# Gathering each run of 256 sorted edges once, and pairing runs with node blocks by tables

### Which function is being tuned?

```python
def _L0_gnn_ref(x, edge_index, W, b):
    h = jnp.einsum('nd,od->no', x, W) + b
    row, col = (edge_index[0], edge_index[1])
    msgs = h[col]
    return jax.ops.segment_sum(msgs, row, num_segments=h.shape[0])
...
    # _L0_ffn_ref, router: src, dst are its own edges plus self loops
    h = (x_flat @ W_gat).reshape(M, HEADS, NUM_EXPERTS)
    a_src = (h * att_src).sum(-1)
    a_dst = (h * att_dst).sum(-1)
    e = jax.nn.leaky_relu(a_src[src] + a_dst[dst], negative_slope=0.2)
    e_max = jax.ops.segment_max(e, dst, num_segments=M)
    ee = jnp.exp(e - e_max[dst])
    denom = jax.ops.segment_sum(ee, dst, num_segments=M)
    alpha = ee / (denom[dst] + 1e-16)
    agg = jax.ops.segment_sum(h[src] * alpha[:, :, None], dst, num_segments=M) ...
    scores = _layernorm(agg, ln_gamma, ln_beta).reshape(M, HEADS, NUM_EXPERTS).mean(1)
    # the two best of four experts, softmax over the two, out = sum of gate * expert
...
    edge_index = jnp.stack([src, dst])
    x = x + _L0_gnn_ref(_layernorm(x, axis=-1), edge_index, L0_gnn_W, L0_gnn_b)
    x = x + _L0_ffn_ref(_layernorm(x, axis=-1)[None], ...)[0]
```

### Which lines change?

- A window is 256 consecutive edges of the sorted chunk, whatever blocks they touch; each is gathered once: 250 + 532 = 782 windows. A step pairs a window with a block: 298 + 580 = 878 steps. A window stays in its slot of the ring of 8 until its last step is done.
- The sorted keys are turned once more at the end, so that they lie by columns; their nodes and indices stay in SBUF (no pairs in DRAM). GpSimd gathers straight from them.
- Tables give for each step the window to wait for and its slot (two register reads on TensorE), the place of its target nodes (a register read on ScalarE, which copies two columns for VectorE's spread, 8 steps ahead), and its block (VectorE, as before); for each window SyncE reads the number of steps after which it is free, counts the landed windows for TensorE and the free slots for GpSimd.
- GpSimd's, VectorE's and TensorE's steps are all written out; before, GpSimd and SyncE ran loops.
- ScalarE takes over VectorE's copy in each turn of the second and third sort.
- The histogram leaves ScalarE and the step loop: VectorE makes 32 columns at once by comparing, after each of 33 blocks of the router's stage, and TensorE multiplies them there; the segment ends come before the last three blocks.

```diff
+    ROWS_RING = 16
+    RELEASE = 5
+    C_WINS = [-(-e // G) for e in C_E]
+    C_STEPS = [w + NB - 1 for w in C_WINS]
...
-    C_STEPS = [-(-((e + NB * (G - 1)) // G) // RING) * RING for e in C_E]
...
 # SyncE
-            def load_step(i, j, first):
-                if not first:
-                    sp.wait_ge(step_done, i * RING + j + 1 - RING)
-                at = sp.value_load(step_tab[0:1, 0, bass.ds(i * RING + j, 1)], min_val=0, max_val=P * sum(C_W) - G)
-                sp.dma_start(idx_slot[:, j, :, :], pairs_d[bass.ds(at, G), :].rearrange("(p t) w -> p t w", p=P)).then_inc(idx_in[j], 16)
+            def note_window(i, j):
+                sp.wait_ge(rows_in[j], 32 * i + 32)
+                sp.sem_inc(landed, 1)
+
+            def free_window(w):
+                steps = sp.value_load(free_tab[0:1, bass.ds(w, 1)], min_val=1, max_val=STEPS)
+                sp.wait_ge(step_done, steps)
+                sp.sem_inc(slot_free, 1)
...
 # GpSimd
-            def gather_step(i, j, first):
-                pool.wait_ge(idx_in[j], 16 * i + 16)
-                if not first:
-                    pool.wait_ge(step_done, i * RING + j + 1 - RING)
-                pool.sem_inc(gathers_begun, 1)
-                for t in range(WIN):
-                    nc.gpsimd.indirect_dma_start(
-                        gathered[:, j, t, :], None, h_d[:, :],
-                        bass.IndirectOffsetOnAxis(ap=idx_slot[:, j, t, 1:2].bitcast(I32), axis=0)).then_inc(rows_in[j], 16)
+            for c in range(CHUNKS):
+                pool.wait_ge(tiles_ready, c + 1)
+                for w in range(C_WINS[c]):
+                    n = WIN_FROM[c] + w
+                    if n >= RING:
+                        pool.wait_ge(slot_free, n - RING + 1)
+                    for t in range(WIN):
+                        at = WIN * w + t
+                        nc.gpsimd.indirect_dma_start(
+                            gathered[:, n % RING, t, :], None, h_d[:, :],
+                            bass.IndirectOffsetOnAxis(ap=tile_cols[c][:, at:at + 1], axis=0)).then_inc(rows_in[n % RING], 16)
...
 # ScalarE
-            def digit(q):
-                if q >= HQ:
-                    act.wait_ge(digit_done, q + 1 - HQ)
-                nc.scalar.activation(oh_hi[:, q % HQ, :], digit_axis[:, 0:64], ACT.Sign, bias=dig_hi[:, q:q + 1])
-                nc.scalar.activation(oh_lo[:, q % HQ, :], digit_axis[:, :], ACT.Sign, bias=dig_lo[:, q:q + 1]).then_inc(digit_ready, 1)
+            def rows_of_step(k):
+                if k == STEP_FROM[1]:
+                    act.wait_ge(tab_ready, 2)
+                if k >= ROWS_RING:
+                    act.wait_ge(onehot_ready, k - ROWS_RING + 1)
+                at = act.value_load(row_tab[0:1, k:k + 1], min_val=0, max_val=ROWS_AT[1] + C_W[1] - WIN)
+                nc.scalar.activation(step_rows[:, k % ROWS_RING, :], edge_rows[:, bass.ds(at, WIN)], ACT.Copy).then_inc(rows_ready, 1)
...
 # TensorE
-            def step(i, j, first):
-                pe.wait_ge(onehot_ready, i * RING + j + 1)
-                pe.wait_ge(rows_in[j], 32 * i + 32)
-                if not (first and j < PRING):
-                    pe.wait_ge(step_added, i * RING + j + 1 - PRING)
+            def step(k):
+                if k == STEP_FROM[1]:
+                    pe.wait_ge(tab_ready, 2)
+                windows = pe.value_load(wait_tab[0:1, k:k + 1], min_val=1, max_val=WINS)
+                slot = pe.value_load(ring_tab[0:1, k:k + 1], min_val=0, max_val=(RING - 1) * WIN * DX)
+                pe.wait_ge(onehot_ready, k + 1)
+                if k >= PRING:
+                    pe.wait_ge(step_added, k + 1 - PRING)
+                pe.wait_ge(landed, windows)
                 for t in range(WIN):
-                    last = nc.tensor.matmul(ps_step[j % PRING], onehot[:, j, t, :], gathered[:, j, t, :],
+                    last = nc.tensor.matmul(ps_step[k % PRING], onehot[:, k % RING, t, :], flat[:, bass.ds(slot + t * DX, DX)],
                                             start=(t == 0), stop=(t == WIN - 1))
                 last.then_inc(step_done, 1)
...
+            def digits(k):
+                pe.wait_ge(digit_ready, k + 1)
+                for q in range(HD):
+                    last = nc.tensor.matmul(ps_hist, oh_lo[:, q, :], oh_hi[:, q, :], start=False, stop=False)
+                last.then_inc(digit_done, 1)
...
 # VectorE
-            def spread(i, j, first):
-                dve.wait_ge(idx_in[j], 16 * i + 16)
-                if not first:
-                    dve.wait_ge(step_done, i * RING + j + 1 - RING)
-                V.scalar_tensor_tensor(out=onehot[:, j, :, :], in0=iota_c[:, :].unsqueeze(1).to_broadcast([P, WIN, P]),
-                                       scalar=block_base[:, bass.ds(i * RING + j, 1)],
-                                       in1=idx_slot[:, j, :, 0].unsqueeze(2).to_broadcast([P, WIN, P]),
+            def spread(k):
+                dve.wait_ge(rows_ready, k + 1)
+                if k >= RING:
+                    dve.wait_ge(step_done, k + 1 - RING)
+                V.scalar_tensor_tensor(out=onehot[:, k % RING, :, :], in0=iota_c[:, :].unsqueeze(1).to_broadcast([P, WIN, P]),
+                                       scalar=block_base[:, k:k + 1],
+                                       in1=step_rows[:, k % ROWS_RING, :].unsqueeze(2).to_broadcast([P, WIN, P]),
                                        op0=ALU.add, op1=ALU.is_equal).then_inc(onehot_ready, 1)
...
+            def digits(k):
+                dve.wait_ge(digit_done, k)
+                some = lambda a, w: a[:, bass.ds(k * HD, HD)].unsqueeze(2).to_broadcast([P, HD, w])
+                axis = lambda w: iota_c[:, 0:w].unsqueeze(1).to_broadcast([P, HD, w])
+                V.tensor_tensor(oh_hi[:, :, :], axis(64), some(dig_hi, 64), ALU.is_ge)
+                V.tensor_tensor(oh_lo[:, :, :], axis(P), some(dig_lo, P), ALU.is_ge).then_inc(digit_ready, 1)
...
             with dve.Fori(0, NCH - 1) as i:
                 for g in range(GG):
                     router_block(i, g, True)
+                    digits(i * GG + g)
```

More of the change, by code:

```diff
@@ L17, with sort_plan @@
 NEG = -3.0e38
-def sort_plan(width):
+def sort_plan(width, by_column):
     steps, cur = [], 0
@@ L64, in sort_plan @@
             add("low", 1 << j, False)
+    if by_column:
+        add("turn", "F")
     return steps, cur
 FIRST_W, SECOND_W, ROUTE_W = 512, 1088, 1088
-PLANS = {"first": sort_plan(FIRST_W), "second": sort_plan(SECOND_W), "route": sort_plan(ROUTE_W)}
+PLANS = {"first": sort_plan(FIRST_W, True), "second": sort_plan(SECOND_W, True), "route": sort_plan(ROUTE_W, False)}
 WIDTHS = {"first": FIRST_W, "second": SECOND_W, "route": ROUTE_W}
@@ L101, in gnn_ffn_kernel @@
     PRING = 4
-    C_STEPS = [-(-((e + NB * (G - 1)) // G) // RING) * RING for e in C_E]
[L103 to L108, removed]
+    ROWS_RING = 16
+    RELEASE = 5
+    C_WINS = [-(-e // G) for e in C_E]
+    C_STEPS = [w + NB - 1 for w in C_WINS]
+    WIN_FROM, STEP_FROM = (0, C_WINS[0]), (0, C_STEPS[0])
+    WINS, STEPS = sum(C_WINS), sum(C_STEPS)
+    halves = lambda n: [(0, n)] if n <= 300 else [(0, n // 2), (n // 2, n)]
+    STEP_PARTS = [halves(n) for n in C_STEPS]
+    WIN_PARTS = [halves(n) for n in C_WINS]
+    LAYS = [[(0, 0), (1, 0)] + [(stage, h) for h in range(len(STEP_PARTS[c])) for stage in (2, 3)]
+            + [(4, h) for h in range(len(WIN_PARTS[c]))] for c in range(CHUNKS)]
+    LAY_MAX = max(b - a for parts in STEP_PARTS + WIN_PARTS for a, b in parts)
     E2_W = E2 // P
-    HQ = 10
-    HCOLS = E2_W
+    HD = 32
     ROUTE_MARKS = 98
@@ L118, in gnn_ffn_kernel @@
     GW = -(-(E2 + P * MARKS) // (P * GG * NCH))
+    HCOLS = HD * GG * (NCH - 1)
+    assert HCOLS >= E2_W
     TG = GW * GG * NCH
@@ L155, in gnn_ffn_kernel @@
         o += 2 * E2_W
+        key2 = big[:, o - 2 * E2_W:o - 2 * E2_W + TG + 1].bitcast(I32)
         raw_at = o
[L157 to L161, removed]
+        edge_rows = big[:, raw_at:raw_at + 2 * FIRST_W + 2 * RAW_W[1]]
+        ROWS_AT = (0, 2 * FIRST_W)
         rows_raw, cols_raw = [], []
@@ L166, in gnn_ffn_kernel @@
             o += 2 * (FIRST_W, RAW_W[1])[c]
+        tile_rows = [edge_rows[:, ROWS_AT[c]:ROWS_AT[c] + C_W[c]] for c in range(CHUNKS)]
+        tile_cols = [edge_rows[:, ROWS_AT[c] + (FIRST_W, RAW_W[1])[c]:ROWS_AT[c] + (FIRST_W, RAW_W[1])[c] + C_W[c]].bitcast(I32)
+                     for c in range(CHUNKS)]
         block_over = big[:, o:o + C_STEPS[1]]
@@ L319, in gnn_ffn_kernel @@
             s("sums_ready"), s("count_done"), s("steps_ready"), s("steps_done"), s("tab_ready"))
-        pairs_ready, pairs_stored = s("pairs_ready"), s("pairs_stored")
-        idx_in = [s(f"idx_in{j}") for j in range(RING)]
+        tiles_ready, rows_ready, landed, slot_free = s("tiles_ready"), s("rows_ready"), s("landed"), s("slot_free")
         rows_in = [s(f"rows_in{j}") for j in range(RING)]
@@ L379, in gnn_ffn_kernel @@
```

(169 more changed lines are left out.)

120 lines of the change are left out of this document (46 added, 74 removed).

### What did one profiled run look like?

The page is one execution under the profiler, slowest core; times in us unless marked ns, Lnnn a source line. Parts: engine busy times, 40 slices in busy tenths (PEclk is TensorE's granted clock), DMA queues, the critical chain, the costliest instruction groups (busy, mean ns, idle before and its releaser), DMA issues.

```text
span 4108.8 us, 46450 instructions
## 1 busy us (share of the span) xinstructions
PE 2513.7 (61%) x8346; PEld 1557.6 (38%) x8346; DVE 1960.9 (48%) x5219; ACT 1095.3 (27%) x2841; POOL 2899.7 (71%) x2979
## 2 busy tenths in 40 slices
PE   3766555665555666667666664876676666667620
PEld 2444434444444443334443443543343333333310
DVE  8677777787778533333333335322222222222229
ACT  4364222222222322222222221322122212222210
POOL 3477777777777777777777774777777777777750
PEclk9877777777777778887878776898888888888865
DMA  4144444445444444444444443322222222222226
GB/s 147 62 107 111 109 108 106 117 107 97 112 109 108 123 115 115 115 115 114 115 116 116 115 116 90 85 46 46 43 46 41 43 41 43 44 37 46 41 82 251
DMA packets 329588, 380.23 MB, mean 93 GB/s; under 512 B 187900, under 2 KB 255349, under 8 KB 329440
## 3 DMA queue, kind: packets, MB, share of 16 engines
q0 software_dynamic: 121408, 268.68, 28.0%
q1 hardware_dynamic: 205120, 107.19, 9.0%
q10 hardware_dynamic: 2912, 2.75, 0.2%
HBM read 316.47 MB, written 61.89 MB: 92 GB/s over the span
## 4 chain that ended last, share of the span: by engine, by line
PE 28%; POOL 26%; issue 22%; DVE 16%; DVEq 5%; ACT 1%; DMA 1%; POOLq 0%; SPq 0%; ACTq 0%
POOL big L643 25%; PE ps L943 24%; DVEq L1292 4%; DVE big L1047 4%; DVE big L1048 3%; DVE big L1057 2%; DVE big L1058 2%; DVE big L1293 2%; PE ps L892 1%; PE ps L894 1%; POOL big L656 1%; DVE big L1555 1%; PE ps L870 1%; ACT junk L698 1%; DVE mid L1283 1%
## 5 line engine op out<-in xcount | busy, mean ns | idle before, releaser
L622 POOL DMA_INDIRECT gathered<-h_d,idx_slot x1776 | 1744.7, 982 | 584.4 <-issue 507.0
L943 PE MATMUL ps<-gathered,mid 128*128 128x280 f32 x3552 | 1333.6, 518 | 589.7 <-issue 394.7
L643 POOL DMA_INDIRECT big<-tab_d,big x1080 | 1027.8, 952 | 329.1 <-issue 329.1
L943 PEld LDWEIGHTS ps<-gathered,mid 128*128 128x128 f32 x3552 | 772.2, 241 | 969.2 <-issue 589.8
L1293 DVE TENSOR_TENSOR big<-big,ps 128x280 f32 x888 | 396.2, 446 | 955.0 <-PE ps L943 778.6
L981 PE MATMUL ps<-late,weights 128*128 128x512 f32 (+1 forms) x832 | 410.7, 645 | 402.2 <-ACT gathered L806 395.6
L768 ACT ACTIVATE oh_hi<-digit_axis,big 128x64 bf16<-128x64 f32 x1024 | 350.3, 342 | 950.7 <-PE ps L949 909.7
L1283 DVE SCALAR_TENSOR_TENSOR mid<-iota_c,big,idx_slot 128x256 f32<-128x256 f32 x888 | 428.1, 482 | 27.5 <-DVE big L1058 5.3
L990 PE MATMUL ps<-weights,gathered 128*128 128x256 f32 x1568 | 390.9, 393 | 39.1 <-ACT gathered L806 39.1
L981 PEld LDWEIGHTS ps<-late,weights 128*128 128x128 f32 x832 | 167.0, 216 | 622.0 <-ACT gathered L806 426.0
L769 ACT ACTIVATE oh_lo<-digit_axis,big 128x128 bf16<-128x128 f32 x1024 | 396.1, 387 | 0.0
(11 more groups left out here) (272 smaller groups left out, 1724.5 us busy)
## 6 DMA issues: line engine op xcount, KB each, us to landing
gathered<-h_d,idx_slot POOLq DMA_INDIRECT x1776, 2.8
y_d<-mid SPq DMA_DIRECT2D x48, 512.0 KB, 3.0
big<-tab_d,big POOLq DMA_INDIRECT x1080, 2.4
weights<-y_d SPq DMA_DIRECT2D x16, 1024.0 KB, 7.7
idx_slot<-pairs_d SPq DMA_DIRECT2D x888, 2.0 KB
sums_d<-big SPq DMA_DIRECT2D x36, 360.0 KB, 2.3
gathered<-y_d SPq DMA_DIRECT2D x8, 1024.0 KB, 7.9
h_d<-gathered SPq DMA_DIRECT2D x25, 280.0 KB, 2.3
```

Of the source, the lines that this page charges most:

```text
L622: nc.gpsimd.indirect_dma_start(gathered[:, j, t, :], None, h_d[:, :], bass.IndirectOffsetOnAxis(ap=idx_slot[:, j, t, 1:2].bitcast(I32), ax ...
L643: nc.gpsimd.indirect_dma_start(edge_ring[:, g, q, :], None, tab_d[:, :], bass.IndirectOffsetOnAxis(ap=gat_slot[:, g, q:q + 1], axis=0)).th ...
L943: last = nc.tensor.matmul(ps_step[j % PRING], onehot[:, j, t, :], gathered[:, j, t, :], start=(t == 0), stop=(t == WIN - 1))
```

### What were the times without the change?

| | |
|---|---|
| time, median of 3 | 4110.87 us (4110.05 to 4114.77) |
| the profiled execution | 4110.61 us, span 4108.8 us |
| GpSimd busy | 2899.7 us (71%) |
| TensorE busy | 2513.7 us (61%), mean granted clock 0.793 |
| VectorE busy | 1960.9 us (48%) |
| ScalarE busy | 1095.3 us (27%) |
| gathers of the step loop, line 622 | 1776, 1744.7 us busy, 584.4 us idle before them |
| gathers of the router, line 643 | 1080, 1027.8 us busy, 329.1 us idle before them |

### What happened to the run time?

Change in run time: +1.5%.

The changed kernel takes 4170.8 us (median of 4, 4169.3 to 4172.3), the kernel before 4110.46 us beside it: a ratio of 1.0147 (95% interval 1.0134 to 1.0161). It is 60 us slower; 3985 us was forecast, in a range from 3935 to 4075 us.

What follows compares the result with a forecast made beforehand. VectorE was taken to set the pace during the sorts, GpSimd's gathers after them and in the router's stage. 4111 - 124 - 20 + 10 = 3977 us, rounded up for TensorE's loads to 3985 us, range 3935 to 4075 us.

Steps and rivals of the forecast that it cites:

- The step loop: Step loop after the sorts, paced by GpSimd: 446 steps at 2.30 us instead of 458 at 2.51, 124 us less.
- the sort phase: Steps beside the two sorts: VectorE still pays 2.60 us each; fewer TensorE waits and one copy less save perhaps 20 us.
- TensorE's register reads: Step loop: two added reads per step, about 1.0 us beside 1.60 us busy, partly under matmuls; TensorE stays below 2.30 us.
- Its rival: Step loop: reads do not overlap matmuls, 2.8 us per step on TensorE, 4270 us in all; slower given 0.12.
- the histogram in the router's stage: Router's stage: about 6 us more VectorE work per block, VectorE idle three quarters; 10 us added for slower gathers only.

### Why was the prediction wrong?

**The main cause.** The change gains 116 us in the step loop and loses 177 us in the router's stage, where it puts the histogram: 4170.8 us instead of 4110.5. With the histogram alone put back into the step loop the kernel took 3994.2 us. In the router's stage the histogram has two costs that lie over each other, and each of them alone keeps most of the loss. VectorE's compares read an axis (the numbers to compare with) and the targets, both from SBUF; four kernels differ only in the place of the compares and of the axis:

| VectorE's compares | axis in SBUF | axis in PSUM |
|---|---|---|
| behind the block (the change) | 4170.8 us | 4160.3 us |
| ahead of the block | 4132.6 us | 3988.6 us |

Taking away one cost wins 38 us (the order) or 10 us (the memory), taking away both wins 182 us.

- *GpSimd is held up.* The stage was paced by 1080 gathers, one per 1.255 us. In the trace a gather that starts under one of the two new compares of a block ends 0.8 us behind the compare's end: under the longer one, of 4.42 us, it takes 4.03 us instead of 0.95. Over 33 blocks the 1080 gathers kept GpSimd busy 1169.8 us for 1027.8 before, and took 1501.3 us from first to last for 1355.6, 146 us more. With the axis in PSUM and nothing else changed, the long compare still took 4.41 us, the longest gather 1.36 us and the 1080 gathers 1027.5 us of busy time; with the compares ahead of the block as well they were back at 1354.9 us from first to last. The Trainium skill, page SBUF — State Buffer, section Who interferes with whom, states that a VectorE instruction with two SBUF inputs contends with a GpSimd instruction that reads SBUF, and one with a single SBUF input outside the 2-port modes does not. The trace agrees, by the 4.03 and 1.36 us above: the gathers take their indices from SBUF. No run put the other input in PSUM, or a gather's indices elsewhere. In the same section the page reports a probe in which a `tensor_tensor` did not stall a DMA; here one stalled the gathers issued from GpSimd by up to 3.2 us, and the measurement decides.
- *A circle of waits.* TensorE's histogram products for a block come behind an expert and wait for VectorE's compares; those stood behind the block's scans, which wait for ScalarE's exponent, and this stands behind the same expert's output. Compares, products, expert, exponent and scans thus ran one after another, 129.5 us per chunk (three blocks and four experts), where the gathers needed 113. TensorE waited up to 15.4 us for a pair of compares, and its clock was at 0.50 in the wait: 5.4 of the 129.5 us went to products at a lower granted clock behind the waits. With the compares put ahead of the block these waits were gone, and with them the 29 us by which the time after the last router gather had grown (222.1 for 192.7 us, then 193.1). The memory of the axis alone then made 4132.6 us or 3988.6, and with the axis in PSUM the order alone made 4160.3 us or 3988.6.

**The step loop: right in kind, 116 us for 144.** The forecast had 124 us from the part after the sorts, 446 steps at 2.30 us with GpSimd setting the pace. There the steps ran at 2.31 us (216 in 500), and the last spread started 117 us earlier than before (2397.5 for 2514.5 us). It had 20 us more from the sort phase, by fewer waits on TensorE and one copy less for VectorE, while the pace stayed VectorE's. The pace did stay, but no gain came: spreads lie 2.61 us apart for 2.60, and 447 of them started by 1400 us for 446. In the stretch from 740 to 1000 us VectorE sat idle 20.9 us before its spreads where it had been 6.3 us; 9.5 us of the 20.9 were waits for ScalarE's turn copies and 4.8 us for the target nodes that ScalarE now fetches.

**TensorE's register reads: right, they fit.** The forecast took the two reads that each step adds on TensorE to be about 1.0 us, partly under the matmuls. Its rival, which would have made the kernel slower, had them add 1.2 us (not its own 1.0) outside the matmuls. One read took 0.30 us, with 0.15 us of register work and 0.02 us of check, so two are about 0.94 us, and the step still ran at GpSimd's pace of 2.31 us. The kernel became slower, but not in this way.

**The step that failed: the histogram in the router's stage at 10 us; it cost 177.** The prediction counted 6 us of VectorE work per block (6.7 us were measured) in an engine idle three quarters of the stage, took the order of the work to keep no engine waiting, and allowed 10 us for slower gathers without a row behind the figure. The sort phase alone would have been a mild guide: there VectorE ran 0.75 us instructions with two SBUF inputs one behind the other, and a gather took 1.018 us instead of the later 0.956. Both halves of the step failed. A compare of 4.42 us held a gather about 3 us and the shorter one, of 2.29 us, another by about 1 to 1.5 us, and the held engine was the one that set the pace: 146 us, not 10. And idle time says nothing of order: in the changed kernel VectorE's idle time lies before the exponent arrives (39.3 us at the longest), so work put behind the block comes late for TensorE, and TensorE's new wait makes the next exponent late.

### What carries over to other kernels?

Before work goes to an engine because it is idle, draw the order in which each engine's list meets the others': a product that waits for work that waits for the same engine's own last result closes a circle, and placing that work ahead of the wait opened it here at no cost. Where gathers issued from GpSimd set the pace, look at their longest, not only their median, beside each long VectorE instruction with two SBUF inputs; one input in PSUM freed them here. Shorter instructions in place of the long one were not tried. If an edit that removes a plain cost gains almost nothing, try it together with the other suspect before dropping it: here 10 and 38 us alone were 182 us together.

### What did the runs show of the hardware?

A compare of 4096 elements per partition took the same time with one input in PSUM as with both in SBUF (4414 and 4417 ns), but it held a GpSimd gather only in the second case: 4.03 us for 0.95, until 0.8 us behind the compare's end. Its group in the changed kernel (busy, mean ns):

```profile
L1466 DVE TENSOR_TENSOR oh_lo<-iota_c,big 128x4096 bf16<-128x4096 f32 x33 | 145.8, 4417 | 0.0
```

In the traces the hold ended with the instruction: under the compare of 2.29 us a gather took 2.04 us. Beside the 0.75 us instructions of the sort phase, two SBUF inputs each, a gather took 0.06 us more on average (1.018 for 0.956 us), a difference that no run here took apart.

TensorE's granted clock was 0.50 while it waited for the compares from 3176 to 3181 us, 0.77 in the 11 us behind the wait and 1.00 after; the first 16 products of an expert took 8.58 us there and 7.08 us at 1.00.
